# Expert outputs weighed in one VectorE product and added by GpSimd, in a four-block mixture-of-experts tower

**Trace summary.** How to read it: one execution, slowest core, us unless ns; L and a number is a source line. 1 busy time by engine, 2 the same in 40 slices (tenths; PEclk the granted TensorE clock), 3 DMA queues, 4 the chain that set the end, 5 groups by cost and what they waited for, 6 DMA issues and landing times.

```text
span 303.0 us, 7247 instructions; the slowest of 8 cores (291.5 to 303.0 us)
## 1 busy us (share of the span) xinstructions
PE 237.9 (79%) x2794; PEld 175.9 (58%) x2794; DVE 193.5 (64%) x593; ACT 160.5 (53%) x267; POOL 98.7 (33%) x104
## 2 busy tenths in 40 slices
PE   0377869937999888879977984977679899799693
PEld 0022326524776545536967872766469878687692
DVE  0022057527889989995766587896584644866874
ACT  1012322836899889995554853424245645445451
POOL 7000121435698879945500632000302000001010
PEclk9999995989999999999755897556558999999998
DMA  6999999998220100103022000000000000000000
GB/s 153 259 252 240 248 237 242 226 224 268 54 65 4 38 0 9 30 2 141 24 48 77 0 3 0 1 0 2 0 1 0 2 0 3 1 2 0 2 5 13
DMA packets 11537, 21.78 MB, mean 72 GB/s; under 512 B 7264, under 2 KB 8560, under 8 KB 10352
## 3 DMA queue, kind: packets, MB, share of 16 engines
q1 hardware_dynamic: 11216, 21.27, 28.1%
q10 hardware_dynamic: 288, 0.07, 0.1%
HBM read 19.88 MB, written 0.39 MB: 67 GB/s over the span
## 4 chain that ended last, share of the span: by engine, by line
PE 43%; DVE 21%; DMA 13%; issue 10%; ACT 8%; POOL 2%; SPq 0%; POOLq 0%; DVEq 0%; ACTq 0%
DMA IMAGES<-in_x 13%; PE PS L1378 10%; PE PS L1367 5%; PE PS L1058 4%; PE PS L833 3%; DVE BIG L1003 3%; ACT XT L1037 2%; ACT BIG L1037 2%; DVE HO L1421 2%; DVE XT L1003 2%; PE PS L1101 1%; DVE XS L540 1%; PE PS L491 1%; PE PS L1872 1%; PE PS L885 1%
## 5 line engine op out<-in xcount | busy, mean ns | idle before, releaser
L1378 PE MATMUL PS<-p_w,BIG 128*128 128x128 f32 x352 | 61.2, 303 | 6.1 <-DVE XO L1421 2.7
L1378 PEld LDWEIGHTS PS<-p_w,BIG 128*128 128x128 f32 x352 | 51.9, 211 | 10.1 <-ACT BIG L1396 7.9
L1396 ACT ACTIVATE BIG<-PS,p_b 128x256 f32<-128x256 f32 x88 | 40.2, 474 | 30.9 <-PE PS L1367 30.0
L1367 PE MATMUL PS<-XS,WSPLIT 128*128 128x256 f32 x176 | 43.8, 349 | 2.1 <-DVE XS L540 2.1
L1037 ACT ACTIVATE BIG<-BIG 128x1408 f32<-128x1408 f32 (+3 forms) x22 | 34.3, 1596 | 2.9 <-POOL BIG L1003 2.1
L1037 ACT ACTIVATE XT<-XT 128x1408 f32<-128x1408 f32 (+3 forms) x22 | 34.3, 1594 | 1.4 <-POOL XT L1003 0.9
L1367 PEld LDWEIGHTS PS<-XS,WSPLIT 128*128 128x128 f32 x176 | 29.7, 220 | 5.2 <-DVE XS L540 2.2
L1003 POOL TENSOR_TENSOR BIG<-p_w,WORK 128x640 f32<-128x640 f32 (+3 forms) x20 | 29.6, 1496 | 7.5 <-PE PS L1058 6.0
L833 PE MATMUL PS<-IMAGES,p_rowmap 112*32 112x448 f32 x112 | 17.6, 764 | 16.9 <-DMA IMAGES<-in_x 16.9
L1003 DVE TENSOR_TENSOR XT<-p_w,PS 128x1024 f32<-128x1024 f32 (+4 forms) x29 | 30.0, 1066 | 1.2 <-PE PS L1058 1.2
L1003 DVE TENSOR_TENSOR BIG<-p_w,PS 128x1024 f32<-128x1024 f32 (+3 forms) x24 | 25.6, 1098 | 0.8 <-PE PS L1058 0.7
(11 more groups left out here) (259 smaller groups left out, 408.7 us busy)
## 6 DMA issues: line engine op xcount, KB each, us to landing
IMAGES<-in_x SPq DMA_DIRECT2D x7, 1568.0 KB, 22.7
p_w<-in_w SPq DMA_DIRECT2D x2, 1024.0 KB, 5.2
XT<-in_x SPq DMA_DIRECT2D x1, 1568.0 KB, 28.4
p_w<-in_w SPq DMA_DIRECT2D x2, 544.0 KB, 4.9
LNB<-XA SPq DMA_DIRECT2D x32, 32.0 KB, 5.4
p_w<-in_w SPq DMA_DIRECT2D x3, 256.0 KB, 3.3
p_w<-in_w SPq DMA_DIRECT2D x1, 512.0 KB, 4.9
p_w<-in_w SPq DMA_DIRECT2D x1, 288.0 KB, 4.5
```

What stands on the lines that cost most here:

```text
L1367: ins = nc.tensor.matmul(PS[:, ZBANKS[k % 3], 0:2 * GC], w1_part(n, low, c), XS[:, g, :], start=low == 0, stop=low == 1)
L1378: ins = nc.tensor.matmul(PS[:, YBANKS[Y_OF[k] % 2], block(j, P)], HB[:, k % 3, block(TI * (j % 2) + j // 2, P)], down_weights(n, c), start ...
L1396: nc.scalar.activation(HB[:, k % 3, :], PS[:, ZBANKS[k % 3], 0:2 * GC], GELU[n], bias=w[f"b1_{n}"][:, c:c + 1]).then_inc(s_hact, 1)
```

**Timings so far.**

| what | value |
|---|---|
| median of 3 runs | 303.72 us (302.06 to 308.18) |
| profiled execution: its own time | 304.75 us |
| profiled execution: span of the slowest core | 303.0 us (cores 291.5 to 303.0) |
| TensorE busy | 237.9 us (79%) |
| VectorE busy | 193.5 us (64%) |
| ScalarE busy | 160.5 us (53%) |
| GpSimd busy | 98.7 us (33%) |
| chain that ended last, by engine | TensorE 43%, VectorE 21%, DMA 13%, issue 10%, ScalarE 8%, GpSimd 2% |

**Computes.**

```python
def expert_block(tokens, w1, b1, w2, b2, act):      # one of four, after an attention-like mixer
    gate  = softmax(logits(tokens)); rw, re = top_k(gate, 2)      # two experts for each token
    combine = zeros(N, E).at[arange(N), re].set(rw / rw.sum())
    out = 0                                         # block 1: out = tokens
    for e in range(E):                              # E = 8, 8, 8, 16 in blocks 0 to 3
        h = act(tokens @ w1[e] + b1[e])
        y = h @ w2[e] + b2[e]
        out = out + combine[:, e:e + 1] * y         # every expert is computed, most weights are 0
    return out

h = tok(x)                                          # 64 images, 64 tokens each, 64 features
h = h + mixer0(ln(h)); h = h + experts0(ln(h))      # experts0 and 3: layer norm of (x + out)
h = h + mixer1(ln(h)); h = h + experts1(ln(h))
h = h + mixer2(ln(h)); h = h + experts2(ln(h))
h = h + mixer3(ln(h)); h = h + experts3(ln(h))
```

**Modification.** VectorE no longer adds each expert into the tokens. For each step that gives an output, except the last of each group of a block, one product over both tiles (and both experts in block 1) is written to one of ten turns of 256 elements in the buffer WORK, and GpSimd adds it to the tokens with one instruction for each expert. The last step of each group (it "closes") stays on VectorE in the old form, and waits until GpSimd has added all others. The b2 term is copied from PSUM to a turn by VectorE and added by GpSimd as well. GpSimd's splits of block 3's first weights move from slots 4 to 11 to slots 86 to 93. The core of the diff, with `...` for what is left out:

```diff
-        s_scaled = sem("expert_added")
+        s_weighed, s_closed, s_summed = sem("expert_weighed"), sem("last_expert_added"), sem("weighed_added")
+        WEIGHED = WORK[:, :].rearrange("p (turn n) -> p turn n", n=TJ * P)
...
-        SPLIT_FROM = (9, 4)
+        SPLIT_FROM = (9, 86)
...
-                pe.wait_ge(s_scaled, TJ * OUTPUTS_BEFORE[k - 1])
+                outputs_taken(pe, k - 1)
...
-        def expert_scale(v, k):
+        def closes(k):
             n, g, c = STEPS[k]
-            for i, (o, e) in enumerate(OUTPUTS_AT[k]):
-                v.wait_ge(s_down, k + 1)
-                if e == 0:
-                    if n == 0:
-                        v.wait_ge(s_imgs, 2)
-                        v.wait_ge(own_base, 1)
-                    else:
-                        v.wait_ge(route[n]["split"], g + 1)
-                        if n == 1:
-                            v.wait_ge(s_based, g + 1)
-                for j in range(TJ):
-                    if e > 0:
-                        v.wait_ge(s_scaled, TJ * (o - 1) + j + 1)
-                    acc = summed(n, g)[:, j, :]
-                    nc.vector.scalar_tensor_tensor(out=acc, in0=PS[:, YBANKS[Y_OF[k] % 2], block(2 * j + i, D)], scalar=combine_weights(n, g)[:, j, e:e + 1],
-                                                   in1=acc, op0=ALU.mult, op1=ALU.add).then_inc(s_scaled, 1)
+            return c == NCH[n] - 1
+
+        def outputs_taken(pe, before):
+            done = [k for k in range(before) if OUTPUTS_AT[k]]
+            if done:
+                if closes(done[-1]):
+                    pe.wait_ge(s_closed, TJ * sum(len(OUTPUTS_AT[k]) for k in done if closes(k)))
+                else:
+                    pe.wait_ge(s_weighed, sum(not closes(k) for k in done))
...
+        def weighed_turn(v, item):
+            m, _ = WEIGHED_AT[item]
+            if m >= 10:
+                v.wait_ge(s_summed, ADDS_BEFORE[m - 9])
+            return WEIGHED[:, m % 10, :]
...
+        def expert_weigh(v, k):
+            n, g, c = STEPS[k]
+            if not OUTPUTS_AT[k]:
+                return
+            if OUTPUTS_AT[k][0][1] == 0:
+                if n == 0:
+                    v.wait_ge(s_imgs, 2)
+                else:
+                    v.wait_ge(route[n]["split"], g + 1)
+            v.wait_ge(s_down, k + 1)
+            bank, e, count = YBANKS[Y_OF[k] % 2], OUTPUTS_AT[k][0][1], len(OUTPUTS_AT[k])
+            if closes(k):
+                v.wait_ge(s_summed, adds_of(n, g))
+                closed = TJ * sum(len(OUTPUTS_AT[x]) for x in range(k) if closes(x))
+                for i in range(count):
+                    for j in range(TJ):
+                        if i > 0:
+                            v.wait_ge(s_closed, closed + j + 1)
+                        acc = summed(n, g)[:, j, :]
+                        nc.vector.scalar_tensor_tensor(out=acc, in0=PS[:, bank, block(2 * j + i, D)], scalar=combine_weights(n, g)[:, j, e + i:e + i + 1],
+                                                       in1=acc, op0=ALU.mult, op1=ALU.add).then_inc(s_closed, 1)
+            else:
+                turn = weighed_turn(v, ("step", k))
+                weights = combine_weights(n, g)[:, :, e:e + count].unsqueeze(3).broadcast_to([P, TJ, count, D])
+                of = PS[:, bank, 0:TJ * P].rearrange("p (j i d) -> p j i d", i=2, d=D)[:, :, 0:count, :]
+                nc.vector.tensor_tensor(turn[:, 0:TJ * count * D].rearrange("p (j i d) -> p j i d", i=count, d=D), of, weights, ALU.mult
+                                        ).then_inc(s_weighed, 1)
+
+        def expert_add(p, k):
+            n, g, c = STEPS[k]
+            if not OUTPUTS_AT[k] or closes(k):
+                return
+            p.wait_ge(s_weighed, sum(1 for x in range(k + 1) if OUTPUTS_AT[x] and not closes(x)))
+            add_weighed(p, n, g, ("step", k), len(OUTPUTS_AT[k]))
+
+        def add_weighed(p, n, g, item, count):
+            if n == 0:
+                p.wait_ge(own_base, 1)
+            elif n == 1:
+                p.wait_ge(s_based, g + 1)
+            else:
+                p.wait_ge(route[n]["split"], g + 1)
+            m, before = WEIGHED_AT[item]
+            turn = WEIGHED[:, m % 10, 0:TJ * count * D].rearrange("p (j i d) -> p j i d", i=count, d=D)
+            for i in range(count):
+                if before + i > 0:
+                    p.wait_ge(s_summed, before + i)
+                nc.gpsimd.tensor_tensor(summed(n, g), summed(n, g), turn[:, :, i, :], ALU.add).then_inc(s_summed, 1)
+                added[0] = before + i + 1
...
         def bias_dve(v, n, g):
             b = ring.wait_filled(v, ("bias", n, g))
-            if n == 0:
-                v.wait_ge(own_base, 1)
-            if n == 1:
-                v.wait_ge(s_based, g + 1)
-            v.wait_ge(s_scaled, emitted[0])
-            nc.vector.tensor_tensor(summed(n, g), summed(n, g), PS[:, b, 0:GC].rearrange("p (j e) -> p j e", e=D), ALU.add
-                                    ).then_inc(ring.drain(("bias", n, g)), 1)
-            ring.wait_drained(v, ("bias", n, g))
-
-        emitted = [0]
+            nc.vector.tensor_copy(weighed_turn(v, ("bias", n, g))[:, 0:GC], PS[:, b, 0:GC]).then_inc(ring.drain(("bias", n, g)), 1)
+
+        def bias_pool(p, n, g):
+            ring.wait_drained(p, ("bias", n, g))
+            add_weighed(p, n, g, ("bias", n, g), 1)
...
-            v.wait_ge(s_scaled, TJ * (OUTPUTS.index((n, g, NE[n] - 1)) + 1))
+            v.wait_ge(s_closed, TJ * sum(len(OUTPUTS_AT[k]) for k, x in enumerate(STEPS) if closes(k) and x <= (n, g, NCH[n])))
...
+            p.wait_ge(s_summed, added[0])
...
-                    expert_scale(v, STEP_IN[t - DOWN_AFTER])
-                    emitted[0] = TJ * OUTPUTS_BEFORE[STEP_IN[t - DOWN_AFTER] + 1]
+                    expert_weigh(v, STEP_IN[t - DOWN_AFTER])
 
         def blocks_pool(p):
-            running = threads(p, (None, a1_pool, a2_pool, a3_pool), finish_pool)
+            running = threads(p, (a0_pool, a1_pool, a2_pool, a3_pool), finish_pool)
             for t in range(SLOTS):
                 for thread in running:
                     thread.run(t)
+                if t - DOWN_AFTER in STEP_IN:
+                    expert_add(p, STEP_IN[t - DOWN_AFTER])
```

More of the change, by code:

```diff
@@ new lines, in outputs_taken, with weighed_items @@
+        def outputs_taken(pe, before):
[5 more added lines that the diff above has]
+                    pe.wait_ge(s_weighed, sum(not closes(k) for k in done))
+        def weighed_items():
+            items, thread = [], {t: [] for t in range(SLOTS)}
+            for n, g in BLOCKS:
+                thread[AT[n, n, g][LENGTH[n] - 1] + 1].append(("bias", n, g))
+            for t in range(SLOTS):
+                items += thread[t]
+                k = STEP_IN.get(t - DOWN_AFTER)
+                if k is not None and OUTPUTS_AT[k] and not closes(k):
+                    items.append(("step", k))
+            adds = [len(OUTPUTS_AT[x[1]]) if x[0] == "step" else 1 for x in items]
+            return {x: (m, sum(adds[:m])) for m, x in enumerate(items)}, [sum(adds[:m]) for m in range(len(items) + 1)]
@@ new lines, in build, with adds_of @@
+        WEIGHED_AT, ADDS_BEFORE = weighed_items()
+        def weighed_turn(v, item):
[3 more added lines that the diff above has]
+            return WEIGHED[:, m % 10, :]
+        def adds_of(n, g):
+            return max(before + (len(OUTPUTS_AT[x[1]]) if x[0] == "step" else 1) for x, (_, before) in WEIGHED_AT.items()
+                       if (STEPS[x[1]][0:2] if x[0] == "step" else x[1:]) == (n, g))
+        def expert_weigh(v, k):
[25 more added lines that the diff above has]
+                                        ).then_inc(s_weighed, 1)
@@ L1425, in bias_pe @@
+        added = [0]
         def bias_pe(pe, n, g):
@@ L1459, in a0_dve, with a0_pool @@
             bias_dve(v, 0, g)
+        def a0_pool(p, g):
+            yield 6
+            bias_pool(p, 0, g)
         def finish_dve(v, m, n, g):
@@ L1712, in a1_pool @@
             stats_rstd(p, lnm[1], g, g, LNS)
+            yield 15
+            bias_pool(p, 1, g)
         def a2_buffers(g):
@@ L1846, in a2_pool @@
             twice_normed(p, lnm[2], g, LNS)
+            yield 18
+            bias_pool(p, 2, g)
         def wide(g):
@@ L1989, in a3_pool @@
             stats_rstd(p, lnm[3], g, g, LNS)
+            yield AFTER + 8
+            bias_pool(p, 3, g)
         def blocks_pe(pe):
```

**Outcome.** Slower: a run takes 3.4% more time than it did.

The changed kernel takes 315.44 us (median of 4 runs, 314.1 to 316.82) against 304.88 us of the kernel before beside it: a ratio of 1.034, 95% interval 1.0275 to 1.0405. It is slower by about 10.5 us. The profiled execution took 316.82 us, its slowest core 314.9 us. From the page of the changed kernel: busy time of each engine, then two of the rows that cut the span into 40 slices.

A forecast was written before the change was run, and what follows sets the result against it. From 170 us on a chain passing between TensorE and VectorE was taken to bound the kernel. About 4 us saved on it, less about 3 us back through GpSimd, made net 1 to 2 us less: 302 us, range 297 to 307.

The forecast's parts named there:

- What GpSimd gives back: Expert blocks: eight closes 0.3 to 0.5 us later, some 14 rstd operations a quarter us; half on chain, about 3 us back.
- VectorE's saving: Expert additions on the chain from 170 us on: 8.6 us shrink by 40 to 50%, about 4 us.
- The splits: GpSimd's moved splits of block 3's first weights: cost nothing if block 3's first step comes after them.
- The other side: GpSimd's queue holds up rstd, norm and closes; 1 us at each of 8 closes gives 310 us; slower by over 2%: 0.13.

**Why the prediction was wrong.**

**What the outcome is due to.** The main cause is GpSimd's new work, in the way of VectorE and so of TensorE: it costs about 12 to 13 us from the first to the last up-projection, 11.1 us lost there and the 1 to 2 us that VectorE's products bring by themselves. With GpSimd's additions left out, and the splits in their old slots, the kernel took 302.22 us (0.9915 of before, 0.9851 to 0.998); with the additions in and the splits there, 317.16 us. Two parts of it were measured. Of the changed kernel's 11.1 us, 3.8 went when the splits (the eight GpSimd instructions that compute the low part of block 3's weights) alone were put where no router runs (311.52 us), and 3.5 when the closing steps no longer depended on GpSimd's sums (311.71 us). They were measured apart, not together, so their sum need not be exact. The rest, 5 to 6 us with the saving added back, goes with GpSimd's time itself: its queue ahead of the rstd operations (the power operations on which a layer norm of VectorE waits), and its hold on VectorE's instructions. With fills that read nothing in place of the additions 2.3 us of it went, on the profiled execution alone; how the rest divides between queue and hold no run shows.

**What GpSimd gives back, forecast about 3 us.** This is the step that failed most. The forecast counted half of eight closes at 0.4 us and of fourteen rstd operations at a quarter us. VectorE's waits for the closes came to 4.1 us and those for the rstd to 7.8 us, where the kernel before shows 1.6 in all and the one without additions 2.6. An addition ahead of an rstd of 0.71 us delays not only that rstd: VectorE's queue stands still for about 1.0 us (0.4 without the additions), the product behind it frees a PSUM bank late, and TensorE stops for 0.7 to 0.9 us. The closes alone were worth 3.5 us, because several sums can stand in the queue at once (two additions and the one of the b2 term at the close of a group of block 1, 1.20 us of VectorE's idle time), not one of 456 ns.

**VectorE's saving, forecast about 4 us on the chain.** The instructions were costed rightly: the product took 286 ns (291 forecast), the one of 256 elements 413 (420). VectorE's busy time fell by 9.4 us and not by the 14 forecast, as its instructions took about 4 us longer beside GpSimd's. But the share of the chain was taken as what can be saved. With GpSimd's additions left out, the up-projections took 1.0 us less at the median of the cores, 1.9 us less on the three cores that ran at the clock of before, and the kernel 0.85% less, which is 2.6 us with an interval from 0.6 to 4.5. So the saving was probably about half of the forecast. That TensorE's own work was nearly as late where VectorE's additions stood on the chain would explain it; no run shows that.

**The splits, forecast to cost nothing if block 3 starts after them.** The condition held (the last split starts at 244.4 us, block 3 at 269.7) and the step still failed. It looked at who waits for the result, not at what runs beside the instruction. Beside two splits, four router instructions of VectorE took 2.00 us instead of 0.63, and TensorE waited 2.81 us. With the splits moved alone in the old kernel the loss at that place was 0.4 us, as GpSimd then ran ahead of its slots; only among additions that wait for VectorE did they meet the router.

**GpSimd's hold on VectorE, not in the forecast.** Over all cores of the changed kernel, the router instruction of line 461 (128x8, two inputs in SBUF) took 221 ns at the median with nothing of GpSimd beside it, and 556 ns at the mean beside splits; beside an rstd operation of 128x2 it took 220 ns. The `tensor_scalar` of line 479 took 283 ns alone, 333 ns at the mean beside an addition (128x16), and up to 781 ns beside a split and an addition (128x8). The product, which reads PSUM and one SBUF tensor, took 291 ns at the median either way. The Trainium skill, GPSIMD Engine Reference, section Specifications, says that GpSimd's SBUF interfaces are shared with VectorE and contend with instructions that have two SBUF inputs or run in a two-port mode. By that rule the instruction of line 461 would be held up and the product would not, and beside the splits the trace agrees; beside the 128x2 operations it shows no hold. The instruction of line 479 has one SBUF input; the Trainium skill's VectorE: DVE Perf Modes, in the section The perf-mode tier table, gives such a float32 tensor_scalar the double rate in SBUF, which comes from using both read ports, and by that it would be held up too: it took 427 ns at the mean in the stretch with the splits against 291 ns with the splits elsewhere.

**TensorE's clock, not in the forecast.** From 230 to 290 us the kernel before kept 1.00. The changed kernel's slowest core fell to 0.50 (1.2 GHz) at 245, 269 and 296 us, each time after TensorE had waited. With the splits put back in their old slots and the additions kept, two cores had no such stretch in block 3's group 1 and took 9.02 us from its step 2 to its step 10, the others 10.6: one is worth 1.6 us there. So a wait of TensorE cost more than its length. How much it came to can be estimated. Up to the start of block 2 the changed kernel had spent 7.6 us more at 1.2 GHz than before (medians of the cores, 49.9 and 42.3); in the kernel before, one core with 4.8 us more there came 1.4 us later than the others, so this is some 2 us. The three later stretches at 1.6 us each are some 5. So up to about 7 of the 11.1 us came by way of the clock, by this estimate. They are not a part beside the others but inside them, since the stretches came behind the waits.

**The direction.** The other side was named rightly, GpSimd's queue holding up rstd and closes, and priced at 310 us; but as a remote case, with a chance of 0.13 of slower by over 2%, and with 1 us at each close as its whole price. It acts at the rstd operations of every block as well, and the splits came on top.

**What to carry to other kernels.**

Work that moves to an idle engine brings its queue with it: list what that engine already does on the path (here fourteen rstd operations of 0.7 us) and count each new instruction ahead of one, with what stands behind its reader. Ask also what runs beside the moved work, not only who waits for its result; an instruction placed in a free slot drifts to another place once its queue waits for other engines. A share of the chain is not yet what a saving brings; the kernel with the new cost taken out measures it. Where the clock can fall, compare cores that ran as long at the same clock.

**What the runs showed of the hardware.**

- VectorE's small instructions with two SBUF inputs can take two to three times as long beside a large GpSimd tensor_tensor: 221 ns became 556 ns on average beside splits of 128x256 (0.7 us), but stayed at 220 ns beside GpSimd operations of 128x2, though these take 0.7 us too. Instructions that read PSUM and one SBUF tensor did not change (291 ns at the median).
- A GpSimd memset that reads nothing (128x432, 0.46 us) held up a float32 tensor_scalar with one SBUF input, 338 ns at the mean against 288 ns (128x16, 32 instructions each, over all cores of the kernel with the fills), about as much as an addition did (333 against 282 ns in the changed kernel). It did not hold up the instruction with two SBUF inputs: 215 ns beside it against 221 ns (8 instructions).
- Waits of TensorE of 0.5 to 3 us in a busy stretch were followed by a half-clock stretch, worth 1.6 us in block 3, on some cores and not on others with the same schedule; three cores of the kernel without additions lost 2.8 us so in block 3 (11.53 us against 8.75 from step 2 to step 10 of its group 1).
